# Fewer SyncE instructions per expert, rows of two tiles per transfer, three experts loaded ahead, and large and small experts by turns

## The chip, the cores and the metric

The kernel runs on one core of one Trainium2 chip. The metric is the device time of one execution in microseconds (us), as the median over runs.

## The reference, cut to what matters

2048 tokens of width 256 go through two layers, each an attention to a context of equal length and a feed-forward part. The diff touches the first layer's feed-forward part, a mixture of 64 experts of which each token takes 8:

```
x = x + L0_attention(layernorm(x), ctx, ctx)
logits = h @ gate_w.T                       # h = layernorm(x), 64 experts
topk_w, topk_ids = top_k(softmax(logits), 8); topk_w /= topk_w.sum()
g, u = h_e @ w_gate[e].T, h_e @ w_up[e].T   # h_e: the tokens of expert e; 192 wide
out  = (silu(g) * u) @ w_down[e].T
x = x + sum over the 8 choices of topk_w * out
x = x + L1_attention(layernorm(x), ctx, ctx); x = x + L1_ffn(layernorm(x))
```

## The kernel before, in words

The stages follow each other: `prepare` (normalise, split into bf16 parts), attention `a0` with the class `Route` woven into its steps, `experts`, attention `a1` with the class `Combine`, and `finish` for the last feed-forward part. Each engine's instructions are written out by hand in its own queue; semaphores join them.

**Routing.** Attention `a0` runs 16 steps of half a batch each. SyncE's order in a step is: load the stacked queries and keys of the next step, put the row maxima of the step before into place, and, in the first eight steps, write one blank transfer (`Route.sync`, L856): 8 of the 64 expert lists get 128 blank rows at their head. A row of `k.sorted` (`expert_rows`) holds a normalised token (256 values), its 64 weights and 64 places as int16: 1408 bytes. As soon as VectorE has ranked a batch, GpSimd scatters its rows to the lists, 16 indirect DMAs of 128 rows per batch, 128 in all (L892). Each list is filled so that it ends at a known row and starts right behind its blanks.

After the last step, `make_tables` on VectorE sorts the experts by how many tokens they have, and writes for each position in the walk the expert's number, the first row of each of its tiles, and what is valid in it. A second set of tables serves tiles beyond the static ones (`rest`). TensorE turns both by a matmul with ones; between them it projects the second layer's keys and values, batch by batch (`project_keys`), ScalarE copies and splits them, VectorE takes the remainders, and SyncE writes them out (`write_keys`) through a ring of 4 buffers.

**Experts.** The walk goes by falling number of tokens: 4 experts with 4 tiles of 128 rows, 28 with 3, 32 with 2, so 164 tiles. For expert `q` SyncE loads the number, one first row per tile by `value_load` (with a check of its bounds), one transfer per tile (L1275), gate/up weights (L1236) and three pieces of the down weights (L1240 to L1242). Rings hold 3 experts' rows and 3 experts' weights. SyncE waits for a rows slot on `turned` (TensorE's transposes), `taken` and `marks` (VectorE), for a weight slot on `gu_cut` and `down_cut`.

TensorE's order in step `q` is: gate, transposes of `q+1`, mixed, more transposes, up, then the down projection of `q-1`. Each product is three fp32r matmuls on high and low parts. ScalarE's order is: round the gate/up weights of `q+1` (L1430), silu, round the rows of `q+1`, silu, round the down weights, round the hidden values, scale the results of `q-1` (L1469). VectorE forms the low parts and the product of silu and up. GpSimd scatters each result tile to `k.outs` (L1321).

Of the kernel before, what the change touches and what calls it, by code (L numbers as in the profile page):

```python
# [7 lines left out]
F32 = mybir.dt.float32  # L8
# [8 lines left out]
P = 128  # L17
# [18 lines left out]
SEQUENCE = list(range(EXPERTS))  # L36
KIND_TILES = [RANK_TILES[r] for r in SEQUENCE]
MOST = max(RANK_TILES)
STATIC = sum(KIND_TILES)
REST = 112  # L40
# [4 lines left out]
ROUTE_RING = 3  # L45

# [638 lines left out]
class Route:  # L685
# [8 lines left out]
    def open(self, nc, k, ctx, sem, ps):  # L694
# [10 lines left out]
        self.spare_i = sb("spare_i", [P, E, MOST], I32)  # L705
        self.reset = sb("reset", [P, 2, E], F32)
# [7 lines left out]
        self.blank = sb("blank", [P, ROW], F32)  # L714
# [38 lines left out]
        self.kinds_ready, self.rest_ready = sem("kinds_ready"), sem("rest_ready")  # L753
        self.wk = sb("wk", [P, DC, DC, P], F32)
# [96 lines left out]
    def sync(self, sp, st):  # L851
        n = 4 * st[0] + st[1]
        if n < 8:
            sp.wait_ge(self.blank_set, 1)
            lists = self.k.sorted.rearrange("(e n) w -> n e w", e=EXPERTS)[0:P, 8 * n:8 * n + 8]
            sp.dma_start(lists, self.blank[:].unsqueeze(1).to_broadcast([P, 8, ROW])).then_inc(self.blanked, 16)  # L856

    def sync_last(self, sp):
        for b in range(BATCH):
            self.write_keys(sp, b)  # L860
        for j in range(KEYS):
            sp.wait_ge(self.keys_out[j], 32 * BATCH // KEYS)
        sp.wait_ge(self.blanked, 16 * 8)

    def gpsimd(self, pool):
# [4 lines left out]
        nc.gpsimd.iota(self.order_i[:], [[-1, E]], base=E, channel_multiplier=0).then_inc(self.numbered, 1)  # L870
# [6 lines left out]
        nc.gpsimd.memset(self.reset[:, 1, 0:1], 0.0).then_inc(self.converted, 1)  # L877
        nc.gpsimd.tensor_copy(self.token[:], self.token_i[:]).then_inc(self.converted, 1)
# [30 lines left out]
    def vector(self, dve, st, s, divided):  # L909
# [72 lines left out]
        elif slot == 14:  # L982
# [5 lines left out]
            nc.vector.tensor_scalar(self.idx[:, self.pair(i, u), :], self.top[:], -1.0, float(EXPERTS * LIST + P), ALU.mult, ALU.add).then_inc(self.slots_ready, 1)  # L988
# [16 lines left out]
    def make_tables(self, dve):  # L1005
# [37 lines left out]
        then(nc.vector.tensor_scalar(k.kinds[:], kind_i[0:1], -1.0, float(E - 1), ALU.mult, ALU.add))  # L1043
        then(nc.vector.tensor_copy(picked, kind_n))
        then(nc.vector.tensor_copy(key[0:1], k.kinds[:]))
# [30 lines left out]
        for b in range(2, BATCH):  # L1076
            if b + 1 < BATCH:
                self.rest_keys(dve, b + 1)
            self.low_keys(dve, b)
# [5 lines left out]
        then(nc.vector.scalar_tensor_tensor(k.rest[:, 0, :], self.diagonal[0:1, 1, :], float(LIST), self.diagonal[0:1, 0, :], ALU.mult, ALU.add))  # L1085
        then(nc.vector.tensor_copy(k.rest[:, 1, :], self.diagonal[0:1, 1, :]))
# [32 lines left out]
    def tensor_last(self, pe):  # L1119
# [51 lines left out]

def load_expert_rows(eng, k, t, u, j):
# [4 lines left out]
def experts(nc, k):  # L1177
# [6 lines left out]
    with ExitStack() as ctx:  # L1184
# [3 lines left out]
        R, WR, RR = 8, 3, 3  # L1188
# [1327 lines left out]
```

## Time and profile before

| | us |
|---|---|
| median of 3 runs (lowest to highest) | 1042.72 (1036.45 to 1045.15) |
| the profiled execution, its own time | 1037.43 |
| its span, first to last instruction | 1035.4 |

| engine | busy us | share |
|---|---|---|
| TensorE matmul | 822.8 | 79% |
| VectorE | 724.5 | 70% |
| ScalarE | 596.9 | 58% |
| GpSimd | 385.1 | 37% |

The share is an average over all stages. The attention with routing lies from about 57 to 302 us, the experts from there to 699.8 us, the second attention and the last feed-forward part behind them. SyncE has no busy time of its own in these tables, since DMA issues are not counted; its queue is read from the timeline.

### The profile page before, as it was taken

How to read it: one execution, taken by the hardware profiler on the slowest of the kernel's cores; microseconds unless marked ns; L12 is line 12 of the kernel's file. 1: busy time of each engine (PE TensorE's matmuls, PEld its weight loads, DVE VectorE, ACT ScalarE, POOL GpSimd, SP SyncE). 2: the span in 40 equal slices, each digit the busy share in tenths (PEclk: the TensorE clock that was granted, in tenths of full speed). 3: DMA queues.
4: the chain of work that ended last, by engine and by line, in shares of the span. 5: the costliest groups of instructions: out<-in, count | busy, mean ns of one | idle time of the engine just before them, and what ended most of it. 6: DMA issues, size and time to landing. Idle time of an engine off the chain costs nothing. (4 is left out here: it accounts for less than half of the span.)

```text
span 1035.4 us, 21260 instructions
## 1 busy us (share of the span) xinstructions
PE 822.8 (79%) x6402; PEld 675.4 (65%) x6421; DVE 724.5 (70%) x2031; ACT 596.9 (58%) x1279; POOL 385.1 (37%) x367
## 2 busy tenths in 40 slices
PE   1167788876548999999998888871688899889998
PEld 1124555444437999988898777861467677668887
DVE  5767788876526787777788888865587876746533
ACT  3435565653226787777787777761155556654343
POOL 4510377677721454444453334340353330021100
PEclk9999888888878999999999999995599999989999
DMA  7799786634666877778787777756778754200001
GB/s 229 203 261 267 243 276 227 202 131 154 218 194 185 244 239 232 231 234 233 236 252 234 220 227 233 229 174 264 211 215 230 221 122 119 87 5 21 1 21 42
DMA packets 112965, 195.90 MB, mean 189 GB/s; under 512 B 18368, under 2 KB 83264, under 8 KB 110544
## 3 DMA queue, kind: packets, MB, share of 16 engines
q1 hardware_dynamic: 96784, 149.93, 50.1%
q0 software_dynamic: 16064, 44.58, 11.6%
q8 instruction: 53, 0.87, 0.4%
q14 instruction: 64, 0.52, 0.2%
HBM read 121.30 MB, written 72.88 MB: 188 GB/s over the span
## 5 line engine op out<-in xcount | busy, mean ns | idle before, releaser
L1321 POOL DMA_INDIRECT expert_outs<-ex_result,ex_places x164 | 166.2, 1013 | 229.8 <-ACT ex_result L1469 197.5
L633 ACT ACTIVATE a_probs<-a_ps 128x512 f32<-128x512 f32 (+1 forms) x256 | 133.0, 539 | 83.1 <-PE a_ps L493 45.6
L892 POOL DMA_INDIRECT expert_rows<-rt_rows,rt_idx x128 | 125.1, 978 | 105.9 <-DVE rt_rows L992 68.4
L1367 PE MATMUL ex_ps<-ex_x_high,ex_gu_high 128*128 128x256 f32 (+2 forms) x384 | 133.0, 346 | 23.1 <-DVE ex_x_low L1529 22.4
L476 PE MATMUL a_ps<-stacked_keys,a_qst 96*128 96x256 bf16 (+1 forms) x512 | 110.8, 288 | 36.6 <-DMA stacked_keys<-k_stack 11.6
L1369 PE MATMUL ex_ps<-ex_x_high,ex_gu_low 128*128 128x256 f32 (+2 forms) x384 | 121.8, 317 | 0.0
L1368 PE MATMUL ex_ps<-ex_x_low,ex_gu_high 128*128 128x256 f32 (+2 forms) x384 | 121.7, 317 | 0.0
L493 PE MATMUL a_ps<-a_qst,stacked_keys 98*128 98x256 bf16 (+1 forms) x512 | 105.0, 276 | 6.2 <-ACT a_probs L633 3.3
L574 DVE TENSOR_REDUCE a_negmax<-a_ps 128x2 f32<-128x512 f32 x128 | 84.7, 685 | 28.8 <-PE a_ps L476 28.2
L571 DVE TENSOR_REDUCE a_blockmax<-a_ps 128x3 f32<-128x384 f32 x128 | 69.9, 552 | 41.0 <-PE a_ps L479 39.6
L1383 PE MATMUL ex_ps<-ex_down_high,ex_hidden_high 128*128 128x256 f32 x328 | 93.2, 284 | 2.3 <-ACT ex_result L1469 2.2
L1367 PEld LDWEIGHTS ex_ps<-ex_x_high,ex_gu_high 128*128 128x128 f32 x384 | 73.7, 192 | 31.3 <-issue 30.3
L1384 PE MATMUL ex_ps<-ex_down_low,ex_hidden_high 128*128 128x256 f32 x328 | 92.7, 283 | 0.0
L1385 PE MATMUL ex_ps<-ex_down_high,ex_hidden_low 128*128 128x256 f32 x328 | 92.5, 282 | 0.0
L476 PEld LDWEIGHTS a_ps<-stacked_keys,a_qst 96*128 96x128 bf16 x512 | 49.5, 106 | 63.3 <-issue 23.6
L1349 PE MATMUL ex_ps<-ident,ex_rows 128*128 128x128 f32 x328 | 54.5, 283 | 26.8 <-DMA ex_rows<-expert_rows 26.5
L1368 PEld LDWEIGHTS ex_ps<-ex_x_low,ex_gu_high 128*128 128x128 f32 x384 | 74.1, 193 | 0.6
L1369 PEld LDWEIGHTS ex_ps<-ex_x_high,ex_gu_low 128*128 128x128 f32 x384 | 73.6, 192 | 1.3
L1462 ACT CAST ex_hidden_high<-ex_hidden 128x512 fp32r<-128x512 f32 (+2 forms) x64 | 47.5, 742 | 45.2 <-DVE ex_hidden L1541 45.2
L1518 DVE TENSOR_TENSOR ex_gu_low<-ex_w_gu,ex_gu_high 128x512 fp32r<-128x512 f32 x64 | 44.3, 693 | 37.3 <-ACT ex_gu_high L1430 36.6
L516 PE MATMUL a_ps<-a_probs,a_v_aug 128*32 128x256 f32 (+1 forms) x1024 | 68.5, 390 | 0.0
L1469 ACT ACTIVATE ex_result<-ex_ps,ex_weight 128x256 f32<-128x256 f32 x164 | 66.9, 468 | 2.7 <-PE ex_ps L1385 1.6
(311 smaller groups left out, 2141.8 us busy)
## 6 DMA issues: line engine op xcount, KB each, us to landing
ex_rows<-expert_rows SPq DMA_DIRECT2D x164, 176.0 KB
ex_w_gu<-in_w_gu_dram SPq DMA_DIRECT2D x64, 384.0 KB
gathered<-expert_outs SPq DMA_DIRECT2D x16, 1024.0 KB, 5.8
expert_rows<-rt_blank SPq DMA_DIRECT2D x8, 1408.0 KB
a_qst<-q_stack SPq DMA_DIRECT2D x32, 192.0 KB, 4.5
stacked_keys<-k_stack SPq DMA_DIRECT2D x32, 192.0 KB, 4.4
ex_w_down<-in_w_down_dram SPq DMA_DIRECT2D x64, 96.0 KB
a_qst<-q_stack SPq DMA_DIRECT2D x32, 128.0 KB, 4.3
```

What stands on the lines that cost most here:

```text
L476: last = pe.matmul(bank[:, at:at + keys], qst[0:ROWS, u, s, j * P:(j + 1) * P], kst[0:ROWS, u, s, 0:keys], start=True, stop=True)
L493: last = pe.matmul(bank[:, at:at + SEQ - first], kst[:, u, s, j * P:(j + 1) * P], qst[:, u, s, first:SEQ], start=True, stop=True)
L574: nc.vector.tensor_reduce(negmax[:, u % 2, :, s], ps[:, QK_BANKS[s % 3], :].rearrange("p (j n) -> p j n", j=2), AX.X, ALU.max, negate=True ...
L633: nc.scalar.activation(probs[:, s, 0:cols], ps[:, 2 + s % 2, 0:cols], ACT.Exp, scale=scale).then_inc(exped, 1)
L892: nc.gpsimd.indirect_dma_start(k.sorted, bass.IndirectOffsetOnAxis(ap=self.idx[:, 2 * m + j, s:s + 1], axis=0), self.rows[:, m % ROUTE_RIN ...
L1321: nc.gpsimd.indirect_dma_start(k.outs, bass.IndirectOffsetOnAxis(ap=places[:, t:t + 1], axis=0), result[:, t % R], None).then_inc(placed[t ...
L1367: pe.matmul(bank, high, x_high[:, u, c, 0:tokens], start=(c == 0), stop=False)
L1368: pe.matmul(bank, high, x_low[:, u, c, 0:tokens], start=False, stop=False)
L1369: last = pe.matmul(bank, low, x_high[:, u, c, 0:tokens], start=False, stop=(c == DC - 1))
L1383: pe.matmul(bank, hidden_high[:, u, c, at], down_high[:, u, c, :], start=(c == 0), stop=False)
L1384: pe.matmul(bank, hidden_high[:, u, c, at], down_low[:, u, c, :], start=False, stop=False)
L1385: last = pe.matmul(bank, hidden_low[:, u, c, at], down_high[:, u, c, :], start=False, stop=(c == 1))
```

## The change

The table of expert numbers and the tables of first rows become one (`k.orders`, with the number and one first row per pair of tiles), and one instruction reads all values of an expert. The bounds checks of these loads at run time are left out. Two tiles come in one transfer, in which a partition takes two rows that follow each other, 2816 bytes. For that the blank zone ahead of each list grows from 128 rows to 256 (`ZONE`), and the eight blank transfers write 256 rows per list.

The walk takes one expert of the smaller half, then one of the larger half, and so on. The weight ring has 4 slots, the rows ring 3. Buffers and semaphores of both are made ahead of `prepare`, and two buffers of the first stage lie in them. The first three experts are loaded in `Route.sync_last`: weights after the second key batch is written, rows after all scatters have landed. TensorE projects all key batches ahead of the second table matmul, and VectorE's tables are fewer, wider instructions, two key batches of which come ahead of the tables for the rest.

```diff
-SEQUENCE = list(range(EXPERTS))
+SEQUENCE = [r for pair in zip(range(EXPERTS // 2, EXPERTS), range(EXPERTS // 2)) for r in pair]
+WIDEST = 2
+SPANS = {t: [(a, min(WIDEST, t - a)) for a in range(0, t, WIDEST)] for t in sorted(set(RANK_TILES))}
+ZONE = P * WIDEST
+AHEAD = 3
+ROWS_RING, WEIGHTS_RING = 3, 4
...
-            lists = self.k.sorted.rearrange("(e n) w -> n e w", e=EXPERTS)[0:P, 8 * n:8 * n + 8]
-            sp.dma_start(lists, self.blank[:].unsqueeze(1).to_broadcast([P, 8, ROW])).then_inc(self.blanked, 16)
+            lists = self.k.sorted.rearrange("(e n) w -> e (n w)", e=EXPERTS)[8 * n:8 * n + 8, 0:ZONE * ROW].rearrange("e (p w) -> p e w", p=P)
+            sp.dma_start(lists, self.blank[:].unsqueeze(1).to_broadcast([P, 8, WIDEST * ROW])).then_inc(self.blanked, 16)
 
     def sync_last(self, sp):
-        for b in range(BATCH):
+        k = self.k
+        for b in range(2):
+            self.write_keys(sp, b)
+        sp.wait_ge(self.orders_ready, 1)
+        sp.wait_ge(self.blank_half, 1)
+        for q in range(AHEAD):
+            expert, *_ = load_order(self.nc, sp, k, q)
+            load_gu(sp, k, expert, q, k.gu_in[q])
+            load_down(sp, k, expert, q, k.down_in[q])
+        for b in range(2, BATCH):
             self.write_keys(sp, b)
         for j in range(KEYS):
             sp.wait_ge(self.keys_out[j], 32 * BATCH // KEYS)
+        for done, count in self.attention_done:
+            sp.wait_ge(done, count)
         sp.wait_ge(self.blanked, 16 * 8)
+        for r in range(ROUTE_RING):
+            sp.wait_ge(self.scattered[r], 16 * 2 * TOP_K * len(range(r, BATCH, ROUTE_RING)))
+        for q in range(AHEAD):
+            _, *begins = load_order(self.nc, sp, k, q)
+            load_rows(sp, k, q, begins)
...
+        nc.gpsimd.memset(k.w_down[0:P - HALF, :, 1, :], 0.0).then_inc(self.blank_half, 1)
+        nc.gpsimd.memset(self.below[:], 0.0).then_inc(self.lined, 1)
+        nc.gpsimd.memset(self.line_no[:], 0).then_inc(self.lined, 1)
...
+        for kinds, at, width in spans:
+            count = len(range(*kinds.indices(E)))
+            nc.gpsimd.memset(self.below[:, kinds, at:at + width], float(P * (at + width) - ZONE)).then_inc(self.lined, 1)
+            nc.gpsimd.iota(self.line_no[:, kinds, at:at + width], [[0, count], [-1, width]], base=ZONE,
+                           channel_multiplier=-width).then_inc(self.lined, 1)
...
-        for j in range(MOST):
-            then(nc.vector.tensor_scalar(tiles, picked, float(-P * j), 0.0, ALU.add, ALU.max))
-            then(nc.vector.scalar_tensor_tensor(k.begins[:, :, j], key[0:1], float(LIST), tiles[0:1], ALU.mult, ALU.add))
-            then(nc.vector.tensor_scalar(k.valid[:, :, j], tiles, self.line[:, 1:2], -1.0, ALU.is_ge, ALU.mult))
-            then(nc.vector.scalar_tensor_tensor(k.spare[:, :, j], tiles, self.line[:, 1:2], self.spare_i[:, :, j], ALU.is_lt, ALU.mult))
+        dve.wait_ge(self.lines_ready, 1)
+        then(nc.vector.tensor_tensor(self.starts[:], picked.unsqueeze(2).to_broadcast([P, E, MOST]), self.below[:], ALU.subtract))
+        then(nc.vector.tensor_scalar(self.starts[:], self.starts[:], 0.0, None, ALU.max))
+        nc.vector.scalar_tensor_tensor(k.orders[:, :, 1:1 + MOST // WIDEST], key[0:1].unsqueeze(2).to_broadcast([1, E, MOST // WIDEST]), float(LIST),
+                                       self.starts[0:1, :, 0:MOST:WIDEST], ALU.mult, ALU.add).then_inc(self.orders_ready, 1)
         self.rest_keys(dve, 2)
+        then(nc.vector.tensor_tensor(self.outside[:], self.starts[:], self.lines[:], ALU.is_lt))
+        then(nc.vector.tensor_scalar(k.valid[:], self.outside[:], -1.0, None, ALU.add))
+        then(nc.vector.tensor_tensor(k.spare[:], self.outside[:], self.spare_i[:], ALU.mult))
+        for b in range(2, 4):
+            self.rest_keys(dve, b + 1)
+            self.low_keys(dve, b)
...
-        self.project_keys(pe, 3)
+        for b in range(3, BATCH):
+            self.project_keys(pe, b)
         pe.wait_ge(self.rest_ready, 1)
         pe.matmul(self.ps[:, 0:2 * P], self.ones_f[:], self.diagonal[:].rearrange("p a n -> p (a n)"), start=True, stop=True).then_inc(self.turned, 1)
-        for b in range(4, BATCH):
-            self.project_keys(pe, b)
...
+def load_order(nc, sp, k, q):
+    spans = SPANS[KIND_TILES[q]]
+    _, values = nc.values_load_multi_w_load_instructions(k.orders[0:1, q, 0:1 + len(spans)], [mybir.EngineType.SP])
...
+def load_rows(sp, k, q, begins):
+    for begin, (at, width) in zip(begins, SPANS[KIND_TILES[q]]):
+        sp.dma_start(k.rows[:, q % ROWS_RING, at:at + width].rearrange("p t w -> p (t w)"),
+                     k.sorted[bass.ds(begin, P * width)].rearrange("(p t) w -> p (t w)", p=P)).then_inc(k.lists_in[q % ROWS_RING], 16)
...
-                for q in range(KINDS + 1):
+                for q in range(AHEAD, KINDS + 1):
                     if q < KINDS:
-                        expert = sp.value_load(k.kinds[0:1, q:q + 1], min_val=0, max_val=EXPERTS - 1)
-                        load_rows(q)
+                        expert, *begins = load_order(nc, sp, k, q)
+                        sp.wait_ge(turned, PIECE[q - RR + 1])
+                        sp.wait_ge(marks, q - RR + 1)
+                        load_rows(sp, k, q, begins)
                         wait(sp, gu_cut, 2 * (q - WR + 1))
```

## Rows read from the trace of the kernel before

**Rows 1.** Stretches: busy us of PE, PEld, DVE, ACT, POOL; PEclk, DMA share, GB/s
```profile
330.00:526.00 196.00, 188.45 (x1273) 179.04 (x1274) 152.61 (x326) 153.30 (x333) 94.09 (x93) 1.00 0.79 235
540.00:680.00 140.00, 116.47 (x899) 109.38 (x898) 116.55 (x266) 107.59 (x242) 53.64 (x54) 0.99 0.77 230
```

**Rows 2.** Waits of SyncE's queue, 300 to 690 us: us in total, times, longest
```profile
SPq L862 <- DMA k_stack<-rt_key_parts: 2.9, 1, 2.9
...
SPq L1274 <- PE ex_ps L1349: 1.4, 5, 0.5
```

**Rows 3.** Timeline of SyncE: start, us, line, operation; one expert of 2 tiles
```profile
607.36 1.46 SPq L1275 DMA_DIRECT2D ex_rows<-expert_rows  x2
609.01 0.33 SPq L1236 DMA_DIRECT2D ex_w_gu<-in_w_gu_dram  x1
609.52 0.33 SPq L1240 DMA_DIRECT2D ex_w_down<-in_w_down_dram  x1
...
612.43 1.46 SPq L1275 DMA_DIRECT2D ex_rows<-expert_rows  x2
```

**Rows 4.** Timeline of SyncE, one expert of 3 tiles
```profile
470.70 2.56 SPq L1275 DMA_DIRECT2D ex_rows<-expert_rows  x3
...
476.95 2.57 SPq L1275 DMA_DIRECT2D ex_rows<-expert_rows  x3
```

**Rows 5.** Timeline of SyncE, gate/up issues 4, 32 and 64 of 64
```profile
328.37 0.33 SPq L1236 DMA_DIRECT2D ex_w_gu<-in_w_gu_dram  x1
...
512.99 0.33 SPq L1236 DMA_DIRECT2D ex_w_gu<-in_w_gu_dram  x1
...
682.87 0.33 SPq L1236 DMA_DIRECT2D ex_w_gu<-in_w_gu_dram  x1
```

**Rows 6.** Timeline of GpSimd, scatter of tokens; in brackets idle before, and releaser
```profile
119.48 1.28 POOL L892 DMA_INDIRECT expert_rows<-rt_rows,rt_idx  x1 [61.01 <-DVE rt_rows L992]
...
208.19 1.23 POOL L892 DMA_INDIRECT expert_rows<-rt_rows,rt_idx  x1 [2.79 <-DVE rt_rows L992]
...
288.57 0.96 POOL L892 DMA_INDIRECT expert_rows<-rt_rows,rt_idx  x1 [0.30 <-issue]
```

**Rows 7.** Timeline, all engines, from the routing's end to the first expert
```profile
278.14 1.22 PE L1131 MATMUL a_ps<-rt_diagonal,rt_ones_f 128*128 128x256 f32 x2 [11.15 <-DVE rt_diagonal L1075]
...
297.49 0.62 SPq L826 DMA_DIRECT2D k_stack<-rt_key_parts  x1
...
302.11 0.73 POOL L1315 MEMSET ex_w_down<- 64x768 f32 x1 [12.58 <-POOLq L76]
...
310.70 0.62 ACT L1430 CAST ex_gu_high<-ex_w_gu 128x512 fp32r<-128x512 f32 x1 [14.38 <-DMA ex_w_gu<-in_w_gu_dram]
...
313.73 0.77 PE L1367 MATMUL ex_ps<-ex_x_high,ex_gu_high 128*128 128x512 f32 x1 [2.25 <-DVE ex_x_low L1529]
```

**Rows 8.** Timeline of ScalarE, rounding of gate/up weights: 3 tiles, then 2 tiles
```profile
424.63 0.62 ACT L1430 CAST ex_gu_high<-ex_w_gu 128x512 fp32r<-128x512 f32 x1 [0.27 <-DMA ex_w_gu<-in_w_gu_dram]
...
432.23 0.62 ACT L1430 CAST ex_gu_high<-ex_w_gu 128x512 fp32r<-128x512 f32 x1 [1.60 <-DMA ex_w_gu<-in_w_gu_dram]
...
676.10 0.62 ACT L1430 CAST ex_gu_high<-ex_w_gu 128x512 fp32r<-128x512 f32 x1 [0.36 <-DMA ex_w_gu<-in_w_gu_dram]
...
681.34 0.62 ACT L1430 CAST ex_gu_high<-ex_w_gu 128x512 fp32r<-128x512 f32 x1 [0.53 <-DMA ex_w_gu<-in_w_gu_dram]
```

**Rows 9.** Timeline of SyncE, a blank transfer and the next load
```profile
105.07 0.43 SPq L856 DMA_DIRECT2D expert_rows<-rt_blank  x1
108.31 1.87 SPq L335 DMA_DIRECT2D a_qst<-q_stack  x3
```

**Rows 10.** Stretches of the attention ahead of the experts, columns as in Rows 1
```profile
57.00:118.00 61.00, 46.67 (x367) 26.29 (x366) 43.01 (x113) 30.36 (x67) 0.39 (x1) 0.92 0.85 243
106.00:108.00 2.00, 2.00 (x11) 1.43 (x10) 0.96 (x5) 0.80 (x2) 0.00 (x0) 0.50 1.04 382
...
92.00:93.00 1.00, 0.49 (x5) 0.44 (x5) 0.69 (x2) 0.99 (x3) 0.00 (x0) 1.00 1.02 197
```

More of the change, by code:

```diff
@@ L39 @@
 STATIC = sum(KIND_TILES)
+GROUPS_OF_KINDS = [(4, slice(1, 8, 2)), (3, slice(9, EXPERTS, 2)), (2, slice(0, EXPERTS, 2))]
+WIDEST = 2
+SPANS = {t: [(a, min(WIDEST, t - a)) for a in range(0, t, WIDEST)] for t in sorted(set(RANK_TILES))}
+ZONE = P * WIDEST
+AHEAD = 3
+BOUNDED = "the tables hold indices of experts and rows of lists by construction"
 REST = 112
@@ L45 @@
 ROUTE_RING = 3
+ROWS_RING, WEIGHTS_RING = 3, 4
+HALF = FF - P
 GT = 4
@@ L705, in open @@
         self.spare_i = sb("spare_i", [P, E, MOST], I32)
+        self.line_no = sb("line_no", [P, E, MOST], I32)
+        self.below = sb("below", [P, E, MOST], F32)
+        self.lines = sb("lines", [P, E, MOST], F32)
+        self.starts = sb("starts", [P, E, MOST], F32)
+        self.outside = sb("outside", [P, E, MOST], F32)
         self.reset = sb("reset", [P, 2, E], F32)
@@ L713, in open @@
         self.line = sb("line", [P, 2], F32)
-        self.blank = sb("blank", [P, ROW], F32)
+        self.blank = sb("blank", [P, WIDEST * ROW], F32)
         self.ones_f = sb("ones_f", [P, P], F32)
@@ L987, in vector @@
             dve.wait_ge(own, 30)
-            nc.vector.tensor_scalar(self.idx[:, self.pair(i, u), :], self.top[:], -1.0, float(EXPERTS * LIST + P), ALU.mult, ALU.add).then_inc(self.slots_ready, 1)
+            nc.vector.tensor_scalar(self.idx[:, self.pair(i, u), :], self.top[:], -1.0, float(EXPERTS * LIST + ZONE), ALU.mult, ALU.add).then_inc(self.slots_ready, 1)
         elif slot == 15:
@@ L1075, in make_tables @@
         nc.vector.tensor_scalar(self.diagonal[:, 1, :], k.ident[:], rest_expert, None, ALU.mult).then_inc(self.rest_ready, 1)
-        for b in range(2, BATCH):
+        for b in range(4, BATCH):
             if b + 1 < BATCH:
@@ L1085, in make_tables @@
         then(nc.vector.scalar_tensor_tensor(k.rest[:, 0, :], self.diagonal[0:1, 1, :], float(LIST), self.diagonal[0:1, 0, :], ALU.mult, ALU.add))
+        then(nc.vector.tensor_scalar(k.rest[:, 0, :], k.rest[:, 0, :], float(ZONE - P), None, ALU.add))
         then(nc.vector.tensor_copy(k.rest[:, 1, :], self.diagonal[0:1, 1, :]))
@@ L1213, in experts @@
         row_places = rows[:, :, :, D + EXPERTS:ROW].bitcast(I16)
-        ROWS_IN = [16 * sum(KIND_TILES[q % RR:q + 1:RR]) for q in range(KINDS)]
+        ROWS_IN = [16 * sum(len(SPANS[t]) for t in KIND_TILES[q % RR:q + 1:RR]) for q in range(KINDS)]
         cleared = sem("cleared")
-        gu_in = [sem(f"gu_in{j}") for j in range(WR)]
-        down_in = [sem(f"down_in{j}") for j in range(WR)]
-        rows_in = [sem(f"rows_in{j}") for j in range(RR)]
+        gu_in, down_in, rows_in = k.gu_in, k.down_in, k.lists_in
+        used.extend(gu_in + down_in + rows_in)
         gu_rounded, gu_cut = sem("gu_rounded"), sem("gu_cut")
@@ L2433, in build @@
         constants(nc, k, ctx)
+        early = ctx.enter_context(ExitStack())
+        k.rows = early.enter_context(nc.sbuf_tensor("rows", [P, ROWS_RING, MOST, ROW], F32))
+        k.w_gu = early.enter_context(nc.sbuf_tensor("w_gu", [P, WEIGHTS_RING, DC, 2 * FF], F32))
+        k.w_down = early.enter_context(nc.sbuf_tensor("w_down", [P, WEIGHTS_RING, 2, D], F32))
+        k.gu_in = [early.enter_context(nc.semaphore(f"gu_in{j}")) for j in range(WEIGHTS_RING)]
+        k.down_in = [early.enter_context(nc.semaphore(f"down_in{j}")) for j in range(WEIGHTS_RING)]
+        k.lists_in = [early.enter_context(nc.semaphore(f"lists_in{j}")) for j in range(ROWS_RING)]
         with ExitStack() as first:
             k.ctx_t = first.enter_context(nc.sbuf_tensor("ctx_t", [P, BATCH, DC, SEQ], F32))
-            k.qst0 = first.enter_context(nc.sbuf_tensor("a0_qst", [ROWS + MROWS, 4, HSTEP, SEQ], BF16))
-            k.split_parts = first.enter_context(nc.sbuf_tensor("split_parts", [P, 2, 2, 3, DC * SEQ], BF16))
+            k.qst0 = k.rows[0:ROWS + MROWS].rearrange("p r t w -> p (r t w)")[:, 0:2 * HSTEP * SEQ].bitcast(BF16).rearrange(
+                "p (u h n) -> p u h n", u=4, h=HSTEP)
+            k.split_parts = k.w_gu[:].rearrange("p r c n -> p (r c n)").bitcast(BF16).rearrange(
+                "p (u k a n) -> p u k a n", u=2, k=2, a=3)
             k.stack0_in = [first.enter_context(nc.semaphore(f"a0_stack_in{j}")) for j in range(4)]
@@ L2446, in build @@
                 experts(nc, k)
+                early.close()
                 first = FirstGroup(nc, k, late)
```

64 lines of the change are left out of this document (30 added, 34 removed).

## The prediction

> **What bounds the kernel now.** I read the 40 slices of the page first, then the table of stretches, SyncE's timeline, the waits, and the timeline around the two places that the diff touches. Most of the time that the change can reach is the expert stage, about 310 to 696 us. There the page is misleading: TensorE is shown busy 188 of 196 us while the experts of 3 tiles run, but only 116 of 140 us with 2 tiles [rows 1]. No engine is full in the second. The reason is SyncE. From 300 to 690 us its queue waits 1.4 us in all for a free rows slot (L1274) [rows 2]: it hardly waits, so it issues without pause. One 2-tile expert costs it 607.36 to 612.43 = 5.07 us [rows 3], one of 3 tiles 470.70 to 476.95 = 6.25 us [rows 4]. The gate/up issues give the same pace over the stage: (512.99-328.37)/28 = 6.59 us per 3-tile expert, (682.87-512.99)/32 = 5.31 us per 2-tile expert [rows 5]. SyncE sets the pace, and every load is used as soon as it lands.
>
> The second limit lies before that stage. The attention ahead of it routes the tokens, and GpSimd scatters them; from 208.19 us on it issues 64 scatters with gaps of about 0.3 us, to 289.5 us [rows 6]. After the last key batch is written, the stage ends at about 302 us [rows 7].
>
> **SyncE's work.** Two issues follow each other by 609.52-609.01 = 0.51 us, and two row issues with one register load between them take 1.46 us, so a load costs about 1.46-0.33-0.51 = 0.62 us [rows 3]. Before, a 2-tile expert had 3 loads and 6 issues; now it has one combined load of two values and 5 issues: 5x0.51+0.15 for the longer last issue = 2.7, plus 0.6 to 1.2 us (one load, or two). With 3 tiles there are 6 issues and three values: 3.2 plus 0.6 to 1.9 us. A pair of both costs SyncE 7.1 to 9.0 us, where it cost 11.3. It is then no longer the slowest, at either bound.
>
> **What is late next.** With loads early, the pair runs at the pace of ScalarE's cycle, which holds its wait for VectorE's product. From one rounding of gate/up weights to the next, less the DMA wait, it takes 432.23-1.60-424.63 = 6.00 us with 3 tiles and 681.34-0.53-676.10 = 4.71 us with 2 [rows 8]. The sum is 10.7; I add 0.1 for the uneven hand-over between a large expert and a small one: 10.8 us per pair against 6.59+5.31 = 11.9. Alternation itself I cost at nothing more: a 2-tile step now scales three results of the expert before, and a 3-tile step two. For 28 pairs the gain is 28x(11.9-10.8) = 30.8 us. The four pairs of 4 and 2 tiles and the ramp I leave as they are. The last expert now has 3 tiles: about 1 us of gate/up, 0.7 of down, 0.4 of scaling and 1.3 of scatter, an estimate from the 2- and 3-tile cycles: +3.4 us. Net **-27.4**. Bounds: at 10.2 per pair (first rival) the stage gains 47.6-3.4 = 44; at 11.4 it gains 14-3.4 = 11. The DMA engines don't become the limit: their share is 0.79 and 0.77 [rows 1], and (0.79x6.59+0.77x5.31)/10.8 = 0.86 even with the rows no cheaper. The fourth weight slot only lengthens the lead.
>
> **The three early experts.** Today the last key write goes out at 297.5 to 298.1 [rows 7], SyncE waits 2.9 us for it [rows 2], to 301.0; GpSimd's next instruction stands at 302.11, the first weights are rounded at 310.70 and the first expert matmul starts at 313.73 [rows 7]. Afterwards all key projections stand ahead of the second table matmul, for which TensorE waits 11.15 us until 278.14 [rows 7]. The key writes then go out by 298.1-11 = 287. What is put ahead of writes 2 to 7 on SyncE is the new wait for the tables, 12 weight issues and 3 loads (6.1+1.9 = 8 us); behind them hang the key ring of 4 and ScalarE's copies 6 and 7. The 11 us cover it; with 3 us for the ring I put the landing at 293 at the latest. GpSimd's scatter ends at 288.57+0.96 = 289.5, with about 2.9 us of landing (as for the key write) at 292.4, so both are there at about the same time. Behind the wait for it stand 3 order loads and 4 row issues, 4x0.51+3x0.6 to 1.2 = 4 to 5.6 us, then the 1.1 us that lie between 301.0 and 302.11: 298. From first rounding to first matmul it is 313.73-310.70 = 3.0 us: 301 against 313.73, **-12.7**, if the scatter ends where it does now. Bounds: 0, when the key writes still end last, and -15.
>
> GpSimd gets 14 more instructions ahead of the scatter; it waits 61 us for the first tokens [rows 6], so they cost nothing, and without that cover 14 us at the 1 us of a scatter. VectorE's tables lose 10 short steps and its load of the number loses a check: I take 0, since the scatter ends last anyway.
>
> **What the diff costs: the blanks.** Rows of two tiles in one transfer need 256 blank rows ahead of each list instead of 128. So eight blank transfers grow from 1408 to 2816 KB. Their packet count stays, each twice as long. The trace shows the price: one is issued at 105.07, the next load at 108.31 [rows 9]; between 106 and 108 us it is alone and moves at 382 GB/s with the engines full [rows 10], so 1.44 MB takes 3.8 us. I take the same rate for long packets: 3.8 us more each, 30 us. The engines are busy 0.85 of 57 to 118 us [rows 10], so 9 us of it can go into gaps; the next step's stacked queries and keys sit in the same queue behind the blank, so the remaining 21 us stretch the attention steps. I take **+20**. GpSimd's uninterrupted scatter starts that much later, because it waits for VectorE's routing (2.79 us before 208.19) [rows 6], and nothing later catches up. Bounds: 0 when everything hides; 49 (last rival). The Trainium skill, "DMA: Bandwidth & Descriptors", section "Anatomy of one DMA", lets the moving part grow as bytes over 436 GB/s; by that the blanks cost an estimated 8x3.3-9 = 17 us and the total is 3 us lower. The measured 382 GB/s is near it, so here the longer packet is no cure.
>
> **Sum.** -27.4 -12.7 +20 = -20.1 us. The profiled execution took 1037.4 us (span 1035.4 and 2 around it), giving 1017.3. It was faster than the median shown by 5.3; on the median's scale 1022.6. I forecast 1019, between them.
>
> **Rivals.**
> 1. *TensorE alone is the bound.* Weight loads are busy 179 of 196 and 109 of 140 us [rows 1], so 6.02+4.15 = 10.2 us per pair if nothing else holds them up. For it: ScalarE's 6.00 holds waits for VectorE, which a mixed order may fill. Against it: those waits are a chain inside one expert, which the order of experts leaves as it is. -44-12.7+20 = -37, about 1001 us. The Trainium skill, "Perfetto Trace Analysis", section "Identifying the Most-Contended Engine", judges TensorE by weight-load busy time and not by matmul busy time; by that rule the 188 busy us overstate the load, and the smaller 179 beside it agrees.
> 2. *The mixed order makes its own bubbles*, or the loads aren't earlier: 11.4 us per pair, stage -11, total -11-12.7+20 = -4, about 1034 us. For it: each step's chain (silu, product, rounding) is now of one size and the scaling of another, and results pass through three banks. Against it: the steps of a mixed order come out nearly even for TensorE, since the small expert's gate/up runs with the large one's down.
> 3. *Slower: the blanks.* In some stretches the queue moves 197 GB/s at full share, as at 92 us [rows 10]. If long packets move at that rate, each blank costs 7.3 us more, 58 in all, 49 after the gaps: -27.4-12.7+49 = +9, about 1046 to 1052. It decides from 40 us of delay in the attention. Against it: the stretch where the blank is alone shows 382.
>
> **How the numbers follow.** Forecast 0.57 (1008 to 1030), rival 1 0.13, rival 2 0.18, rival 3 0.12. From 998 to 1040 all but the outer parts of rivals 1 and 3 are held. A change of 1% (10 us) is about what can be told from none. Faster by over 1% (below 1032): nearly all of the forecast and rival 1, some of rival 2: 0.72. Within 1%: 0.19, slower: 0.09, from rivals 2 and 3.
>
> **What would show it.** Right: SyncE waits for slots in the expert stage; gate/up issues 10.8 us apart per pair; ScalarE hardly waits for weights; first expert matmul 7 us later than 313.73; eight attention steps stretched and the uninterrupted scatter from about 228. Wrong: scatter from 208 as now (blanks hidden), or key writes after the scatter (early loads worth less), or VectorE or TensorE waiting on each other at 11.4 per pair.

## The result, and the profile after

The changed kernel takes 1011.88 us (median of 4 runs, 1009.47 to 1015.67) against 1039.74 for the kernel before in the same comparison: a ratio of 0.973, 95% interval 0.9672 to 0.9789. The profiled execution took 1012.13 us, its span is 1010.3. The forecast was 1019 with a range of 998 to 1040.

Three marks split the 25.1 us by which the span shrank. The last scatter of tokens ends at 306.8 instead of 289.5 us: +17.3. From there to the first expert matmul it takes 15.4 instead of 24.2 us: -8.8. From that matmul to the end of the last result scatter, which I call the expert stage from here on, it takes 352.3 instead of 386.0 us: -33.8. What follows is unchanged (335.8 and 335.7 us).

The table of stretches of the kernel after, for the expert stage and for the attention (columns as in Rows 1):

```profile
345.00:650.00 305.00, 296.15 (x2197) 288.79 (x2196) 261.40 (x597) 257.14 (x572) 143.26 (x145) 1.00 0.81 259
...
57.00:118.00 61.00, 40.06 (x300) 21.87 (x298) 36.33 (x90) 25.21 (x56) 3.66 (x19) 0.92 1.01 338
```

In the expert stage TensorE is now busy 0.97 of the time, where it was 0.83 busy among the 2-tile experts [rows 1]. In the attention the DMA share has gone from 0.85 to 1.01 and TensorE's busy time from 46.67 to 40.06 us [rows 10].

SyncE's queue in the kernel after: its waits from 340 to 650 us, and from its timeline gate/up issues 14 and 64 and between them the row issues of three experts in turn.

```profile
SPq L1337 <- DVE ex_marked L1565: 53.8, 50, 1.9
SPq L1233 <- PE ex_ps L1403: 11.4, 11, 2.3
SPq L1243 <- DVE ex_down_low L1600: 0.9, 1, 0.9
```
```profile
383.42 0.33 SPq L1238 DMA_DIRECT2D w_gu<-in_w_gu_dram  x1
...
444.26 0.90 SPq L1233 DMA_DIRECT2D rows<-expert_rows  x2
...
450.02 0.36 SPq L1233 DMA_DIRECT2D rows<-expert_rows  x1
...
454.77 1.29 SPq L1233 DMA_DIRECT2D rows<-expert_rows  x2
...
644.57 0.33 SPq L1238 DMA_DIRECT2D w_gu<-in_w_gu_dram  x1
```

Before, this queue waited 1.4 us for a slot [rows 2]; now it waits 66.1 of 310 us, nearly all for a free rows slot. A pair of experts takes (644.57-383.42)/25 = 10.45 us, so there are 29.7 pairs in the 310 us, each with 2.2 us of waiting: SyncE's own work per pair is 8.2 us.

ScalarE in the kernel after, the rounding of the hidden values (with the idle time before it):

```profile
542.16 0.83 ACT L1516 CAST ex_hidden_high<-ex_hidden 128x768 fp32r<-128x768 f32 x1 [0.78 <-DVE ex_hidden L1596]
...
547.30 0.62 ACT L1516 CAST ex_hidden_high<-ex_hidden 128x512 fp32r<-128x512 f32 x1 [0.68 <-DVE ex_hidden L1596]
547.82 1.20 ACT L1523 ACTIVATE ex_result<-ex_ps,ex_weight 128x256 f32<-128x256 f32 x3
548.90 0.63 ACT L1484 CAST ex_gu_high<-w_gu 128x512 fp32r<-128x512 f32 x1
...
552.63 0.83 ACT L1516 CAST ex_hidden_high<-ex_hidden 128x768 fp32r<-128x768 f32 x1 [0.78 <-DVE ex_hidden L1596]
```

The waits for weights of rows 8 are gone. What is left idle here are 0.78 and 0.68 us per pair, both for VectorE's product.

The kernel after, timeline around the start of the stage (first scatter; scatter 65 of 128, from which they run without pause; last scatter; early weight loads; key writes; rows; first expert matmul), and the wait of SyncE that ended last ahead of the rows:

```profile
127.10 1.28 POOL L935 DMA_INDIRECT expert_rows<-rt_rows,rt_idx  x1 [66.26 <-DVE rt_rows L1035]
...
224.74 1.22 POOL L935 DMA_INDIRECT expert_rows<-rt_rows,rt_idx  x1 [3.13 <-DVE rt_rows L1035]
...
288.88 0.39 SPq L1238 DMA_DIRECT2D w_gu<-in_w_gu_dram  x1
...
297.01 0.47 SPq L1245 DMA_DIRECT2D w_down<-in_w_down_dram  x1
297.54 0.58 SPq L839 DMA_DIRECT2D v_rows<-rt_v  x1
...
305.43 1.39 POOL L935 DMA_INDIRECT expert_rows<-rt_rows,rt_idx  x1 [0.30 <-issue]
...
310.36 0.58 SPq L841 DMA_DIRECT2D k_stack<-rt_key_parts  x1
315.25 6.22 SPq L1233 DMA_DIRECT2D rows<-expert_rows  x6
...
322.25 0.55 PE L1421 MATMUL ex_ps<-ex_x_high,ex_gu_high 128*128 128x256 f32 x1 [1.80 <-DVE ex_x_low L1584]
```
```profile
SPq L891 <- DMA k_stack<-rt_key_parts: 3.2, 1, 3.2
```

The run of 64 scatters starts 16.6 us later than in rows 6. The rows go out 8.4 us after the last scatter's end: the key writes, pushed behind 12 weight issues, landed last.

### The profile page after: what moved, and what is told of

It is laid out like the page before. It is cut to its first block and busy times, and to the rows that moved or that the text cites. A ratio compares the mean times of both kernels' runs of the same rounds, so it can differ in the third digit from the quotient of the medians.

```text
span 1010.3 us, 20341 instructions
## 1 busy us (share of the span) xinstructions
PE 815.2 (81%) x6421; PEld 673.8 (67%) x6421; DVE 712.0 (70%) x2022; ACT 591.6 (59%) x1279; POOL 383.8 (38%) x380
## 5 line engine op out<-in xcount | busy, mean ns | idle before, releaser
L1375 POOL DMA_INDIRECT expert_outs<-ex_result,ex_places x164 | 161.8, 986 | 192.5 <-ACT ex_result L1523 155.3
L1421 PE MATMUL ex_ps<-ex_x_high,ex_gu_high 128*128 128x256 f32 (+2 forms) x384 | 130.9, 341 | 9.3 <-DVE ex_x_low L1584 9.3
L484 PE MATMUL a_ps<-stacked_keys,rows 96*128 96x256 bf16 x256 | 58.3, 319 | 38.5 <-DMA stacked_keys<-k_stack 26.0
L1516 ACT CAST ex_hidden_high<-ex_hidden 128x512 fp32r<-128x512 f32 x64 | 47.5, 743 | 47.0 <-DVE ex_hidden L1596 47.0
L1403 PE MATMUL ex_ps<-ident,rows 128*128 128x128 f32 x328 | 52.6, 277 | 18.1 <-PEq L84 18.1
L2376 DVE TENSOR_TENSOR ff_hidden_low<-ff_hidden_full,ff_hidden_high 128x512 fp32r<-128x512 f32 x32 | 23.2, 725 | 61.6 <-ACT ff_hidden_high L2339 61.5
L1437 PEld LDWEIGHTS ex_ps<-ex_down_high,ex_hidden_high 128*128 128x128 f32 x328 | 62.5, 191 | 6.0 <-ACT ex_result L1523 4.4
L1584 DVE TENSOR_TENSOR ex_x_low<-ex_ps,ex_x_high 128x512 fp32r<-128x512 f32 (+1 forms) x96 | 58.9, 613 | 9.9 <-ACT ex_x_high L1494 3.9
```

The source lines that it names most:

```text
L1375: nc.gpsimd.indirect_dma_start(k.outs, bass.IndirectOffsetOnAxis(ap=places[:, t:t + 1], axis=0), result[:, t % R], None).then_inc(placed[t ...
L1421: pe.matmul(bank, high, x_high[:, u, c, 0:tokens], start=(c == 0), stop=False)
L1437: pe.matmul(bank, hidden_high[:, u, c, at], down_high[:, u, c, :], start=(c == 0), stop=False)
```

## The experiments

The table puts all runs beside each other, each with its ratio to the kernel before. "Scatter" is the start of the 65th scatter, "first" the first expert matmul, "stage" the expert stage; all three come from the profiled execution.

| kernel | median us | ratio [95%] | scatter | first | stage us |
|---|---|---|---|---|---|
| before | 1039.74 | | 208.2 | 313.7 | 386.0 |
| after | 1011.88 | 0.973 [0.967, 0.979] | 224.7 | 322.3 | 352.3 |
| one_tile | 997.65 | 0.962 [0.956, 0.967] | 206.2 | 306.5 | 352.6 |
| old_order | 1009.07 | 0.974 [0.968, 0.980] | 220.6 | 318.2 | 353.3 |
| blank_only | 1056.47 | 1.019 [1.014, 1.024] | 219.4 | 328.1 | 388.1 |
| alternate_only | 1040.98 | 1.003 [1.000, 1.006] | 212.6 | 316.1 | 393.7 |
| keys_first | 1010.40 | 0.973 [0.968, 0.978] | 223.2 | 320.0 | 352.6 |
| late8 | 1004.83 | 0.969 [0.964, 0.974] | 211.9 | 313.3 | 352.5 |
| fewer_products | 1006.05 | 0.968 [0.963, 0.973] | 223.7 | 318.6 | 351.8 |
| heavy_queue | 1027.36 | 0.988 [0.984, 0.992] | 218.8 | 315.5 | 373.1 |
| fill_wait | 996.59 | 0.958 [0.951, 0.964] | 222.9 | 318.1 | 340.1 |
| combo_all | 983.57 | 0.946 [0.939, 0.952] | 203.7 | 307.9 | 340.0 |
| combo_split | 980.72 | 0.949 [0.944, 0.953] | 202.9 | 302.6 | 340.1 |

Six of these kernels have the attention of the changed one unaltered (after, old_order, keys_first, fewer_products, heavy_queue, fill_wait), and their scatters start anywhere from 218.8 to 224.7. One profiled execution therefore tells that start to some 6 us, while the expert stage repeats within 1 us.

### SyncE made heavy again

```diff
 load_down(sp, k, before, (q - 1) % WR, down_in[(q - 1) % WR])
+for _ in range(3 if q < KINDS else 0):
+    sp.value_load(k.orders[0:1, q, 0:1], min_val=0, max_val=EXPERTS - 1)
```

> The changed kernel with three register loads with bounds checks added to SyncE's work per expert, whose values nothing uses; everything else as changed. Theory A, SyncE's own work per pair is now about 8.3 us (10.45 less 65 us of waits over 29.7 pairs) and sets no pace; with 6 loads of 0.62 us more per pair it is 12.0, the pace of the kernel before comes back, and 29 pairs lose 45 us: 1050 to 1062 us. Rival B, the gain of the expert stage has another source (a fourth weight slot, early loads, rows of two tiles): 1011 to 1016 us.

Gate/up issues 14 and 64, the waits of SyncE from 345 to 640 us, and ScalarE's wait for weights in the same stretch:

```profile
376.65 0.33 SPq L1238 DMA_DIRECT2D w_gu<-in_w_gu_dram  x1
...
667.73 0.33 SPq L1238 DMA_DIRECT2D w_gu<-in_w_gu_dram  x1
```
```profile
SPq L1233 <- PE ex_ps L1405: 3.1, 4, 1.4
...
ACT ex_gu_high L1486 <- DMA w_gu<-in_w_gu_dram: 15.6, 17, 2.4
```

The pair takes (667.73-376.65)/25 = 11.64 us, SyncE hardly waits any more, and the waits for weights come back. Theory A holds: SyncE's work per expert sets the pace once it exceeds the rest. The size was smaller than expected, 20.9 us in the stage instead of 45, for three reasons. A load costs at most (11.64-8.2)/6 = 0.57 us rather than 0.62 (0.55 if the 3.3 us of waits left are taken off). The first 13 gate/up issues cost nothing: issue 14 goes out 61 us after the first expert matmul in both kernels, so only the 25 pairs behind it lose 1.2 us each, 30 us. And SyncE's lead pays for 9 us of that: from its last gate/up issue to the last gate/up matmul it was 20.9 us in the changed kernel and is 11.9 here.

### The order alone, and the old order

In the kernel before, only the order (and the table of ranks to match):

```diff
-SEQUENCE = list(range(EXPERTS))
+SEQUENCE = [r for pair in zip(range(EXPERTS // 2, EXPERTS), range(EXPERTS // 2)) for r in pair]
```

> The kernel before with the experts walked by turns, one of the smaller half and one of the larger; nothing else. Theory A, SyncE's issues set the pace: a pair costs it 5.07+6.25 = 11.3 us where the stage before took 11.9, so 28 pairs gain 17 us, less 3.4 for a last expert of 3 tiles: about 1025 us. Rival B, the order alone brings nothing while SyncE is the slowest: 11.9 us per pair, 1040 to 1043 us. Rival C, the order is most of the gain of the change: 10.5 us per pair, about 1004 us.

SyncE's and ScalarE's waits from 345 to 640 us:

```profile
SPq L1274 <- PE ex_ps L1349: 0.7, 3, 0.3
...
ACT ex_gu_high L1430 <- DMA ex_w_gu<-in_w_gu_dram: 26.6, 22, 2.9
```

Rival B: no gain. SyncE waits 0.7 us in 295, and the pair takes 11.9 us (in a profiled execution that is 7 us above the median). My 11.3 was the sum of two single experts [rows 3, rows 4]; the mean over the stage, 6.59+5.31 = 11.9 [rows 5], was the truer price of SyncE's work, in part because some issues take longer than 0.33 us.

The reverse, the changed kernel in falling order (again with the tables to match):

```diff
-SEQUENCE = [r for pair in zip(range(EXPERTS // 2, EXPERTS), range(EXPERTS // 2)) for r in pair]
+SEQUENCE = list(range(EXPERTS))
```

> The changed kernel with the experts walked by falling number of tokens, as before; everything else as changed. Theory A, turns balance two engines: with 3 tiles TensorE needs 188/196 of 6.59 = 6.34 us per expert, with 2 tiles ScalarE's cycle of 4.71 us is the longer one, 11.05 us per pair against 10.45 by turns, 17 us over 28 pairs, less 3.4 us because the last expert has 2 tiles: about 1025 us. Rival B, the order is neutral once SyncE is no longer the slowest: 10.45 us per pair in sum, 1009 us. Rival C, the turns make bubbles: below 1005 us.

Rival B again: 0.974 beside 0.973, the stage 1.1 us longer. Theory A had the mechanism and the wrong size. Where the pace is steady, the gate/up issues of the 3-tile experts lie (488.41-369.21)/20 = 5.96 us apart (issues 11 to 31), with TensorE's weight loads busy 118.7 of 120 us; those of the 2-tile experts (632.11-540.17)/20 = 4.60 us (issues 41 to 61), where TensorE is busy 87.9 of 95. The stretches of this kernel:

```profile
390.00:510.00 120.00, 120.00 (x848) 118.71 (x847) 101.26 (x222) 100.81 (x224) 61.31 (x61) 1.00 0.80 256
545.00:640.00 95.00, 87.89 (x703) 84.23 (x702) 86.55 (x207) 80.89 (x186) 39.75 (x42) 1.00 0.84 265
```

The sum is 10.56 against 10.45 by turns, so turns save only 0.11 us per pair, 3 us over 28 pairs. By my estimate a walk that ends with 3 tiles instead of 2 gives 3.4 us back; the stage shows a net 1.1 us for the turns, which is as near as one profiled execution of each can tell.

### One tile per transfer

```diff
-WIDEST = 2
+WIDEST = 1
```

> The changed kernel with one tile of rows per transfer again, so that 128 blank rows ahead of each list are enough and the eight blank transfers are back at 1408 KB; everything else stays (one table, order by turns, early loads). Theory A, SyncE has slack and the blanks cost about 17 us: SyncE then needs per pair of experts 13 issues of 0.52 us and two loads of the numbers, about 9.7 us, still under the 10.45 us per pair of the changed kernel, so the expert stage keeps its pace and the uninterrupted scatter starts near 208 instead of 224.7 us; about 995 us. Rival B, the rows of two tiles carry the gain: SyncE is the pace again at 10.7 to 11.3 us per pair, 7 to 24 us over 28 pairs, and the total is 1002 to 1019 us. Rival C, the blanks cost nothing and the later start has another cause: 1012 us.

Scatter 65, the first row issues and the first expert matmul of this kernel, and the waits of SyncE from 345 to 640 us:

```profile
206.23 1.23 POOL L935 DMA_INDIRECT expert_rows<-rt_rows,rt_idx  x1 [3.10 <-DVE rt_rows L1035]
...
296.83 9.93 SPq L1233 DMA_DIRECT2D rows<-expert_rows  x12
...
306.50 0.55 PE L1421 MATMUL ex_ps<-ex_x_high,ex_gu_high 128*128 128x256 f32 x1 [1.79 <-DVE ex_x_low L1584]
```
```profile
SPq L1337 <- DVE ex_marked L1565: 21.1, 32, 1.5
SPq L1233 <- PE ex_ps L1403: 5.0, 7, 1.9
```

Theory A. The stage is as long as with rows of two tiles (352.6 us), SyncE still waits 26.5 us, which leaves it 9.5 us of work per pair, and the scatter is back at 206. In the kernel before, the same 13 issues per pair with 7 checked loads took 11.9 us [rows 5], so 2 combined loads in place of those 7 take 2.4 us off SyncE's work. Whether the combining or the missing checks does it was not tried apart. The rows of two tiles take off another 1.3 us, which the stage has no use for. They help once, at the start: the first row issues, for four experts, take 6.22 instead of 9.93 us, and the first expert matmul follows their start after 7.0 instead of 9.7 us. Net of these 2.7 us, the rows of two tiles cost the kernel some 12 to 14 us (by the ratios, and by the medians).

The Trainium skill, "Perfetto Trace Analysis", section "What 'DMA-bound' means", says that large descriptors are what matters where the issuing engine's queue is the bound. The trace agrees as far as the larger rows lighten SyncE, from 9.5 to 8.2 us per pair. But the lighter register loads had already taken this queue under the 10.45 us that the rest of the stage needs.

### The blanks alone, and the blanks later

In the kernel before, blanks of 256 rows, and the first rows of all lists moved to match:

```diff
-            lists = self.k.sorted.rearrange("(e n) w -> n e w", e=EXPERTS)[0:P, 8 * n:8 * n + 8]
-            sp.dma_start(lists, self.blank[:].unsqueeze(1).to_broadcast([P, 8, ROW])).then_inc(self.blanked, 16)
+            lists = self.k.sorted.rearrange("(e n) w -> e (n w)", e=EXPERTS)[8 * n:8 * n + 8, 0:2 * P * ROW].rearrange("e (p w) -> p e w", p=P)
+            sp.dma_start(lists, self.blank[:].unsqueeze(1).to_broadcast([P, 8, 2 * ROW])).then_inc(self.blanked, 16)
...
```

> The kernel before with the blank zone of each list at 256 rows, so that the eight blank transfers carry 2816 KB; the first rows move by 128, five short VectorE instructions more; nothing else. Theory A, the doubled blanks are what delays the attention of the changed kernel: the uninterrupted scatter starts near 225 to 228 instead of 208.19 us, and the total grows by 16 to 20 us, to 1056 to 1060. Rival B, the price is hidden by the gaps between transfers: within 5 us of the kernel before.

Scatter 65 of this kernel:

```profile
219.35 1.23 POOL L892 DMA_INDIRECT expert_rows<-rt_rows,rt_idx  x1 [2.26 <-DVE rt_rows L992]
```

1.9% slower, [1.4, 2.4], 18.4 us in the medians, with nothing else of the change in it but the moved first rows: theory A. Not all of it is a later scatter, though. Of the 19.7 us by which the span is longer than before, 11.1 lie ahead of the last scatter's end, 3.2 between that and the first expert matmul, 2.1 in the stage and 3.3 behind it; what causes the last three is not shown. The start of scatter 65 is told best by a mean: 221.9 us in the seven kernels with eight early blanks of 256 rows (this one and the six above), 209.0 in the three with 128 rows (before, alternate_only and one_tile, 206.2 to 212.6). That is 12.9 us later.

In the changed kernel, the same eight transfers in later steps:

```diff
-        if n < 8:
+        if 8 <= n < 16:
...
+            m = 8 * (n - 8)
...
```

(and the lists of the transfer start at `m` instead of `8 * n`.)

> The changed kernel with the same eight blank transfers of 2816 KB in the attention's steps 8 to 15 instead of 0 to 7; everything else as changed. Theory A, the price comes from engines that are full in the first steps (share 1.01 to 1.04 from 57 to 160 us) and have room later (0.35 to 0.68 from 160 to 280): the uninterrupted scatter starts near 200 to 210 instead of 224.74 us and the total falls by 10 to 20 us, to 992 to 1002. Rival B, the price is the place in SyncE's queue, since the next step's loads lie behind each blank of 6.9 us wherever it is: within 5 us of 1012.

Stretches of this kernel:

```profile
57.00:118.00 61.00, 49.70 (x421) 29.07 (x421) 52.28 (x146) 36.25 (x80) 10.53 (x27) 0.96 0.49 136
...
160.00:220.00 60.00, 43.28 (x342) 24.80 (x340) 42.80 (x152) 27.55 (x61) 33.57 (x36) 0.82 1.03 387
```

Between the theories, at 1004.83 us, below the changed kernel in the median but with intervals that overlap. Early steps with no blanks run freely (share 0.49, first scatter at 108.7 instead of 127.1), and then the late steps meet the full engines (1.03): from the first scatter to the 65th it takes 103.2 us instead of 97.6. In part the price moves with the transfer.

### The early weights behind the key writes

```diff
+        for b in range(2, BATCH):
+            self.write_keys(sp, b)
         sp.wait_ge(self.orders_ready, 1)
         sp.wait_ge(self.blank_half, 1)
...
             load_gu(sp, k, expert, q, k.gu_in[q])
             load_down(sp, k, expert, q, k.down_in[q])
-        for b in range(2, BATCH):
-            self.write_keys(sp, b)
```

> The changed kernel with the weight loads of the first three experts moved behind all key writes on SyncE; everything else as changed. Theory A, the 8.6 us of early weight issues hold up key writes 2 to 7, whose end (rows issued at 315.25 us) comes after the last scatter has landed (305.43+1.4+2.9 = 309.7): the rows go out near 310.5, 4 to 5 us less, 1007 to 1008 us. Rival B, the weights are then what comes last, or the key writes ended late for another reason: no gain, 1011 to 1013 us.

SyncE's timeline, last key write, first and last early weights, rows:

```profile
299.83 1.30 SPq L841 DMA_DIRECT2D k_stack<-rt_key_parts  x1
303.39 0.39 SPq L1238 DMA_DIRECT2D w_gu<-in_w_gu_dram  x1
...
311.45 0.48 SPq L1245 DMA_DIRECT2D w_down<-in_w_down_dram  x1
313.02 6.22 SPq L1233 DMA_DIRECT2D rows<-expert_rows  x6
```

Rival B. The last key write goes out 10.5 us earlier, as theory A says, but now the weight issues stand in front of the rows until 311.9 us, and the ratio is the same. The 8.6 us of issues cost about as much on one side of the key writes as on the other.

### What bounds the stage now

> The changed kernel without the product of the low part of the gate/up weights: 12 instead of 18 matmuls per expert there, so the output lacks that part of the precision; VectorE still forms the low parts. TensorE loses 6 matmuls of about 0.174 us with 3 tiles and 6 of about 0.12 us with 2, 1.76 us per pair. Theory A, TensorE is the bound now (busy 296 of 305 us): 10.45 falls to 8.7 to 9.3 us per pair, until ScalarE or SyncE (8.3) takes over, and the total by 33 to 50 us, to 962 to 979. Rival B, the chain through ScalarE and VectorE inside one expert (6.00 + 4.71 us of the kernel before) is the bound: it shortens only by its own matmuls, total above 995.

```diff
-pe.matmul(bank, high, x_low[:, u, c, 0:tokens], start=False, stop=False)
-last = pe.matmul(bank, low, x_high[:, u, c, 0:tokens], start=False, stop=(c == DC - 1))
+last = pe.matmul(bank, high, x_low[:, u, c, 0:tokens], start=False, stop=(c == DC - 1))
```

The stretch of the stage, gate/up issues 14 and 64, and ScalarE's wait for VectorE's product in that stretch:

```profile
345.00:640.00 295.00, 250.71 (x1780) 234.45 (x1779) 253.03 (x579) 247.77 (x554) 138.32 (x141) 0.99 0.80 258
```
```profile
379.21 0.33 SPq L1238 DMA_DIRECT2D w_gu<-in_w_gu_dram  x1
...
641.08 0.34 SPq L1238 DMA_DIRECT2D w_gu<-in_w_gu_dram  x1
```
```profile
ACT ex_hidden_high L1515 <- DVE ex_hidden L1595: 40.7, 55, 0.8
```

Rival B: TensorE is idle 44 of 295 us and the pair still takes (641.08-379.21)/25 = 10.47 us. TensorE, though 0.97 busy in the changed kernel, did not set its pace. ScalarE's busy time and this one wait together are 247.8+40.7 = 288.5 of the 295 us. (The span is 5.3 us shorter: 3.7 of it is an earlier start, 0.5 the stage, 1.1 lies behind it.)

> The changed kernel with ScalarE's rounding of the gate/up weights of the expert after next put between the rounding of the down weights and that of the hidden values, where ScalarE waits 0.7 to 0.8 us per expert for VectorE's product; nothing else is moved. Theory A, ScalarE's cycle with this wait is the bound of the expert stage (busy 257.14 and waiting 45.6 of 305 us in the changed kernel): the rounding of 1.02 us fills the wait and a pair falls from 10.45 towards what TensorE takes alone, 9.9 to 10.2 us, so 8 to 16 us less, 996 to 1004 us. Rival B, ScalarE only keeps pace with something else (TensorE, or the transfers): pair 10.45, 1010 to 1014 us.

```diff
+                round_gu(1)
                 for q in range(KINDS):
-                    round_gu(q + 1)
...
                     round_down(q)
+                    round_gu(q + 2)
                     round_hidden(q)
```

ScalarE at the same place as above, and a late stretch:

```profile
541.29 0.83 ACT L1516 CAST ex_hidden_high<-ex_hidden 128x768 fp32r<-128x768 f32 x1
...
546.26 0.62 ACT L1516 CAST ex_hidden_high<-ex_hidden 128x512 fp32r<-128x512 f32 x1 [0.45 <-DVE ex_hidden L1597]
```
```profile
520.00:620.00 100.00, 100.00 (x764) 99.68 (x763) 89.52 (x211) 89.52 (x201) 56.97 (x51) 1.00 0.87 276
```

Theory A: moving one rounding of ScalarE into its wait takes 12.1 us off the stage, a pair falls to 9.97 us, and TensorE's weight loads are now busy 99.68 of 100 us. By this busy time TensorE is the bound here; no run takes work from it in this kernel, so that is argued and not shown.

### Put together

The edits of one_tile, keys_first and fill_wait in the changed kernel, and the blanks over all steps:

```diff
-        if n < 8:
+        if 0 <= n < 16:
...
+            m = 4 * (n - 0)
...
+            sp.dma_start(lists, self.blank[:].unsqueeze(1).to_broadcast([P, 4, WIDEST * ROW])).then_inc(self.blanked, 16)
```

> Everything that was cheaper, in one kernel: one tile of rows per transfer with 128 blank rows per list, the blanks in 16 transfers of 704 KB over all 16 attention steps, the three early weight loads behind the key writes, and ScalarE's rounding of the expert after next in its wait. Theory A: 997.65 for one tile per transfer, less 2 to 5 us for the blanks spread, 2 for the key writes and 8 to 16 for the filled wait, if SyncE's 9.7 us per pair stays under TensorE's 9.9 to 10.2: 975 to 986 us. Rival B, SyncE's 13 issues per pair become the pace again: 10.3 us per pair, 990 us or more.

0.946: 983.57 us, inside theory A's 975 to 986, at 9.93 us per pair. SyncE's waits for rows slots are down to 12.8 us in 295, so this is near the end of its slack, too. one_tile (0.962) and fill_wait (0.015 below the changed kernel) make 0.947 by themselves, so no gain of the other two edits shows. The trace shows a reason: the last scatter ends 2.5 us earlier than in one_tile, but the rows go out at 298.25, 12.6 us after it instead of 8.7, because the early weights stand in front of them.

In that kernel, the early weights between the key writes:

```diff
+        place = {3: 0, 4: 1, 5: 2}
         for b in range(2, BATCH):
             self.write_keys(sp, b)
+            if b in place:
...
+                q = place[b]
+                expert, *_ = load_order(self.nc, sp, k, q)
+                load_gu(sp, k, expert, q, k.gu_in[q])
+                load_down(sp, k, expert, q, k.down_in[q])
```

(`place` gives batches 3, 4 and 5 the experts 0, 1 and 2; the block behind the key writes goes.)

> The kernel with everything that was cheaper, but the weight loads of the first three experts issued one expert at a time, behind key writes 3, 4 and 5, instead of all behind write 7; nothing else. Theory A, the place of these 12 issues on SyncE sets when the first rows go out: there the last scatter was issued at 284.72 us and landed near 288.6, but the rows went out at 298.25, behind weight issues from 287.87 to 296.96. Rows then go out at 289 to 293, 5 to 9 us earlier, 975 to 979 us in all. Rival B, the issues hold up the key writes again as in the changed kernel, or the weights land late: 981 to 985 us.

Timeline of SyncE, last key write and rows:

```profile
286.17 1.21 SPq L841 DMA_DIRECT2D k_stack<-rt_key_parts  x1
292.97 9.93 SPq L1237 DMA_DIRECT2D rows<-expert_rows  x12
```

In the profile the rows go out 8.5 instead of 12.6 us after the last scatter, 4 us of the 5 to 9 expected; the key writes end last again (SyncE waits 4.3 us for them). The ratios (0.949 and 0.946) do not tell the two kernels apart, so in time this is inconclusive.

## Why the prediction came out as it did

**SyncE sets the pace: right, and shown.** Made heavy again it brings the pace of before and the waits for weights back (heavy_queue), and without lighter loads the order alone gains nothing (alternate_only). Its work per pair was put at 7.1 to 9.0 us and is 8.2.

**What is late next: right in mechanism, mis-sized.** The step took ScalarE's cycle, with its wait for VectorE's product, as the next bound. fewer_products and fill_wait show just that: taking work from TensorE changed nothing, filling ScalarE's wait did. The mis-sized term is the 10.8 us per pair, which is 10.45. In the changed kernel the next instruction of a dense ScalarE starts 0.12 us before the recorded end of the one before it (547.82+1.20 = 549.02 against 548.90); I had counted from ends to starts, which is 0.24 too much per pair, and the added 0.1 for uneven hand-over did not appear. The stage gained 33.8 instead of 27.4 us. With 10.45 in the prediction's sum it would be 28x(11.9-10.45)-3.4 = 37.2; where the other 3.4 us go, in the ramp, the four pairs with 4 tiles or the end, stays open.

**Alternation at nothing: right.** old_order's stage is 1.1 us longer, and alternate_only gains nothing.

**The early experts, -12.7: too large, by a slip in the sum.** Measured from the scatter's end to the first expert matmul, the gain is 8.8 us. (That stretch takes 13.1 to 16.7 us in the seven kernels with this part and rows of two tiles, and 21.6 to 27.4 in the three without it. No run takes the early loads alone out.) The step that failed is "The 11 us cover it": the 11 us are spent twice, once to bring the key writes from 298 to 287, and once more to cover the 8 us put ahead of them. Taken once, the prediction's own figures give 298.1-11+8 = 295 for the last key write. It went out at 310.36, which is 293.1 without the 17.3 us by which the scatter ended later. The key writes thus landed last, one of the signs that the prediction had named for early loads worth less. keys_first shows that the other side of the key writes is no better.

**The blanks, +20: right in mechanism, too large.** The engines are full and the attention is later, as said. The scatter ended 17.3 us later in this execution, which has the latest scatter of its kind; by the means, scatter 65 starts 12.9 us later, and taking the wide rows out again gained 12 to 14. The kernel with the blanks alone lost 18.4, but only 11.1 us of its longer span lie ahead of the scatter's end. The prediction's estimate of 17 us, from a figure that the Trainium skill, "DMA: Bandwidth & Descriptors", section "Anatomy of one DMA", gives for transfers issued by GpSimd (SyncE issues the blanks), lies 3 us from that of the measured 382 GB/s. Scatter starts spread by 6 us between executions, so this case does not choose between the two.

**The instructions added to GpSimd and VectorE at nothing:** GpSimd is busy 3.66 us from 57 to 118 us, and then waits 66.26 us for the first tokens. VectorE's tables were not tried by themselves. Nor was the fourth weight slot, but heavy_queue keeps it and loses the pace all the same.

**The sum.** -33.8 -8.8 +17.3 = -25.3, against -20.1 forecast. The total was 7 us lower than the point: two terms were better and one worse than predicted. That it lies so near is in part luck, as the errors of the terms (-6.4 us in the stage, +3.9 at the early experts, -2.7 at the blanks) partly cancel.

**The rivals.** TensorE alone, 10.2 us per pair: it fell, since fewer_products has the same pace. Once ScalarE's wait is filled, TensorE's busy time makes it the likely bound, and at 9.97. Bubbles of the mixed order at 11.4: fell, 10.45. Blanks at 197 GB/s, +49: fell, 11 to 18. The rule of the Trainium skill, "Perfetto Trace Analysis", section "Identifying the Most-Contended Engine", that the engine with the highest occupancy is the one to work on first, would have pointed to TensorE in the changed kernel (weight loads 288.79 of 305 us against ScalarE's 257.14); the runs differ, as the cheaper TensorE of fewer_products gained nothing in the stage.

## What to carry to other kernels

When a change has several parts, price the cost and the gain of each part apart: here the wider rows needed doubled blanks, and without both the changed kernel is 12 to 14 us faster. An engine that is 0.97 busy need not be the bound: look for the engine whose busy time and one recurring wait together fill its cycle, and put independent work into that wait. A queue that no longer sets the pace still has places where its order matters: a block of issues moved ahead of a drain is paid for by whatever stands behind it.

## What the runs showed of the hardware

A bounds-checked register load on SyncE takes 0.55 to 0.57 us when six are added per pair (heavy_queue), more than a DMA issue (0.51 us apart), and neither is counted as busy time, so the queue that set the pace of more than a third of the kernel showed none. DMA engines at shares of 1.01 and 1.03 moved 338 GB/s in one stretch of the attention and 387 in another, so a full share is no measure of what is moved.
